# Query-tile shifts by VectorE over two banks, feed-forward weights in 42 slices, and two smaller reorderings in a three-phase decoder kernel

### What is the reference?

```python
# x (32, 64, 512), ctx (32, 64, 512)
x = layernorm(x + self_attention(x))            # 32 heads of 16, causal
x = layernorm(x + cross_attention(x, ctx))      # "linear" attention, below
x = layernorm(x + (silu(x @ Wg.T) * (x @ Wu.T)) @ Wd.T)   # 512 -> 1792 -> 512, fp16 weights

def cross_attention(q, k, v=k):                 # per batch: (c=64, n=512)
    qh, kh, vh = Wq @ q, Wk @ k, Wv @ v         # each (8 heads, 64, 512)
    qh = softmax(qh, over the 64 of a head) * 64 ** -0.5
    kh = softmax(kh, over the 512 positions)
    context = kh @ vh.T                         # per head, 64 x 64
    out = Wo @ (context.T @ qh) + bo
    return out / norm(out) * g * 8
```

### Which lines change?

It does five things.

1. All four query tiles of a pair are shifted by VectorE, and its maximum, its shift and its sum each take both banks (128x1024) in one instruction, as does ScalarE's exponential. The identity matmuls and the bf16 identity are gone. TensorE's waits for a free bank under keys 0, 1 and queries 2, 3 are now for the shift and no longer for the exponential.
2. The copy of key tile 0 out of the transposes' banks goes from VectorE to ScalarE; the exponential of query tile 3 is issued within its own pair.
3. The three feed-forward weights are loaded in 14 slices each, three slices behind the loads of a pair.
4. The first tile's diagonal keys are loaded by SyncE (5 heads) and ScalarE (3 heads); the split of the last weight of phase 1 comes later on both engines.
5. In the last feed-forward tile the last products are ordered by token tile, and each half is added, measured and stored by itself.

```diff
-                def max_q(i, n):
-                    for b in range(2):
-                        dve.wait_ge(p_done, 16 * i + 8 + 2 * n + b + 1)
-                        top = q_maxv[:, b, :] if n in vector_shifts else q_max[:, b, :]
-                        rows = proj_bank(n, b).rearrange("p (h d) -> p h d", d=HW)
-                        dve.tensor_reduce(top, rows, AX.X, ALU.max, negate=True).then_inc(qmax_done, 1)
-                        if n in vector_shifts:
-                            ...
+                def shift_q(i, n):
+                    dve.wait_ge(p_done, 16 * i + 8 + 2 * n + 2)
+                    dve.tensor_reduce(q_max[:, n % 2, :, :], proj_heads(n), AX.X, ALU.max, negate=True).then_inc(qmax_done, 1)
+                    dve.wait_ge(qmax_done, 4 * i + n + 1)
+                    dve.tensor_tensor(e_heads(n), proj_heads(n),
+                                      q_max[:, n % 2, :, :].unsqueeze(3).broadcast_to([P, 2, XH, HW]),
+                                      ALU.add).then_inc(shift_done, 1)
                 def sum_q(i, n):
-                    for b in range(2):
-                        ...
+                    dve.wait_ge(exp_done, 16 * i + 8 + 2 * n + 6)
+                    dve.tensor_reduce(q_sum[:, n, :, :], e_heads(n), AX.X, ALU.add).then_inc(sum_done, 1)
+                    dve.wait_ge(sum_done, 4 * i + n + 1)
+                    dve.reciprocal(q_inv[:, n, :, :], q_sum[:, n, :, :]).then_inc(inv_done, 1)
                 def exp_q(i, n):
-                    for b in range(2):
-                        ...
+                    act.wait_ge(shift_done, 4 * i + n + 5)
+                    act.activation(e[:, n, :, :], e[:, n, :, :], ACT.Exp).then_inc(exp_done, 2)
# TensorE
-                def shift_q(i, n):
-                    for b in (range(2) if n in tensor_shifts else ()):
-                        pe.wait_ge(qmax_done, 8 * i + 2 * n + b + 1)
-                        pe.matmul(proj_bank(n, b)..., identb[:, :], q_max[:, b, :]..., start=False, stop=True, ...)
                 def project_q(i, n):
+                    if n >= 2:
+                        pe.wait_ge(shift_done, 4 * i + n + 3)
                     for b in range(2):
-                        pe.wait_ge(exp_done, 16 * i + 8 + 2 * n + b + 1)
+                        if n < 2:
+                            pe.wait_ge(exp_done, 16 * i + 8 + 2 * n + b + 1)
# SyncE
-                for w, w_d in ffn_weights:
-                    sp.dma_start(w[:, :, :], w_d).then_inc(ffn_w_in, 16)
+                def load_ffn_weights(f):
+                    (wg, wg_d), (wu, wu_d), (wd, wd_d) = ffn_weights
+                    for w, w_d in ((wg, wg_d), (wu, wu_d)):
+                        sp.dma_start(w[:, :, bass.ds(f * P, P)], w_d[:, :, bass.ds(f * P, P)]).then_inc(ffn_w_in, 16)
+                    sp.dma_start(wd[:, bass.ds(f, 1), :], wd_d[:, bass.ds(f, 1), :]).then_inc(ffn_w_in, 16)
                 with sp.Fori(1, PAIRS - 1) as i:
                     load_next(i)
+                    load_ffn_weights(i - 1)
# first diagonal keys
-            diagonal(0)
+            diagonal(0, range(HC - 3))
# ScalarE
+            high_piece(6)
+            kq(0, 1, True)
+            act.wait_ge(kq_ready, 2)
+            act.wait_ge(zeros_ready, 1)
+            last_diagonal(range(HC - 3, HC - 1))
+            kq(0, 2)
+            last_diagonal(range(HC - 1, HC))
+            kq(0, 3)
+            high_piece(7)
# last feed-forward tile, VectorE
+                def last_rows(p):
+                    dve.wait_ge(tile_done, p + 1)
+                    dve.wait_ge(kept, 2 * NT)
+                    dve.tensor_tensor(y3[:, p:p + 1, :], down(p).unsqueeze(1), x[...], ALU.add).then_inc(y3_done, 1)
+                    dve.wait_ge(y3_done, 2 * NT + 1 + p)
+                    dve.bn_stats(row_stats[:, p, :], y3[:, p, :]).then_inc(y3_stats, 1)
+                    dve.wait_ge(y3_stats, 2 * NT - 1 + p)
+                    ins = dve.bn_aggr(moments[:, p, :], row_stats[:, p, :])
```

More of the change, by code:

```diff
@@ L32, in __init__ @@
         self.k_max, self.k_sum, self.k_inv = sb("k_max", [P, 4, 2, 1]), sb("k_sum", [P, 2, DC]), sb("k_inv", [P, 2, DC])
-        self.q_max, self.q_maxv = sb("q_max", [P, 2, XH], BF16), sb("q_maxv", [P, 2, XH])
+        self.q_max = sb("q_max", [P, 2, 2, XH])
         self.q_sum, self.q_inv = sb("q_sum", [P, 4, 2, XH]), sb("q_inv", [P, 4, 2, XH])
@@ L94, in low_part, with attention_phase @@
     return pool.tensor_tensor(split[rows], raw[rows], split[rows].bitcast(F32), ALU.subtract)
-def attention_phase(nc, semaphores, ps, ident, identb, zeroed, x_d, xT_d, wT_d, b_d, bo_d, bv_d, y1, stats, cross, xwT_d,
+def attention_phase(nc, semaphores, ps, ident, zeroed, x_d, xT_d, wT_d, b_d, bo_d, bv_d, y1, stats, cross, xwT_d,
                     xwv_d, xwoT_d, xbo_d, ctx_d):
@@ L191, in wait_xT, with diagonal @@
                     sp.wait_ge(low_ready, t + 1)
-            def diagonal(t):
+            def diagonal(t, heads=range(HC)):
                 sp.wait_ge(kq_ready, 4 * t + 2)
-                for h in range(HC):
+                for h in heads:
                     sp.dma_start(k_diag[HD * h:HD * h + HD, :, h % (HC // 2), :],
@@ L253, in attention_gpsimd @@
             pool.memset(ident[:, :], 0.0).then_inc(zeroed, 1)
-            pool.memset(identb[:, :], 0.0).then_inc(zeroed, 1)
+            pool.wait_ge(zeroed, 1)
+            pool.affine_select(out=ident[:, :], in_=ident[:, :], compare_op=ALU.not_equal, fill=1.0, base=0,
+                               pattern=[[-1, P]], channel_multiplier=1).then_inc(zeroed, 1)
             pool.wait_ge(zeroed, 2)
[L256 to L259, removed]
             def low_x(t):
@@ L370, in oT, with last_diagonal @@
                    .then_inc(oThi_ready, 1)
[L372 to L375, removed]
+            def last_diagonal(heads):
+                for h in heads:
+                    act.dma_start(k_diag[HD * h:HD * h + HD, :, h % (HC // 2), :],
+                                  kT[HD * h:HD * h + HD, :, :]).then_inc(kdiag_ready, 16)
+            kq(0, 0, True)
+            high_piece(6)
[7 more added lines that the diff above has]
+            high_piece(7)
             def round_cross_operand(n):
@@ L436, in attention_vector, with low_piece @@
                               ALU.subtract).then_inc(xTlow_ready[0], 1)
-            for i in range(len(pieces)):
+            def low_piece(i):
                 dve.wait_ge(w_hi_ready, i + 1)
@@ L440, in attention_vector @@
                                   ALU.subtract).then_inc(w_ready, 1)
+            for i in range(len(pieces) - 1):
+                low_piece(i)
             for s, n in ((t_done, 8), (masked_done, 2), (exp_done, 2), (probT_done, 2), (av_done, 2), (o_ready, 1),
@@ L529, in attention @@
                         normalise(t, 0)
+                if first:
+                    low_piece(len(pieces) - 1)
                 if early:
@@ L672, in attention @@
                 if first:
-                    pe.wait_ge(zeroed, 4)
+                    pe.wait_ge(zeroed, 2)
                 for u in range(4):
@@ L768, in proj_bank, with proj_heads, e_heads @@
             return ps[:, 2 * (s % 2) + b, :]
+        def proj_heads(s):
+            return ps[:, 2 * (s % 2):2 * (s % 2) + 2, :].rearrange("p b (h d) -> p b h d", d=HW)
+        def e_heads(s):
+            return e[:, s, :, :].rearrange("p b (h d) -> p b h d", d=HW)
         def t_bank(b):
@@ L838, in _ @@
                 load_next(0)
-                for w, w_d in ffn_weights:
-                    sp.dma_start(w[:, :, :], w_d).then_inc(ffn_w_in, 16)
+                def load_ffn_weights(f):
[3 more added lines that the diff above has]
+                    sp.dma_start(wd[:, bass.ds(f, 1), :], wd_d[:, bass.ds(f, 1), :]).then_inc(ffn_w_in, 16)
                 with sp.Fori(1, PAIRS - 1) as i:
                     load_next(i)
+                    load_ffn_weights(i - 1)
+                for f in range(PAIRS - 2, ffn_weights[2][0].shape[1]):
+                    load_ffn_weights(f)
             @block.gpsimd
@@ L851, in divide @@
                 def divide(i, n, b):
-                    pool.wait_ge(inv_done, 8 * i + 2 * n + b + 1)
+                    pool.wait_ge(inv_done, 4 * i + n + 1)
                     es = e[:, n, b, :].rearrange("p (h d) -> p h d", d=HW)
@@ L976, in iteration @@
                         split_ctx(i + 1)
+                    copy_k(i, 0)
                     exp_q(i, 0)
@@ L989, in iteration @@
                         split_x(i + 1)
+                    exp_q(i, 3)
                     copy_q(i, 0)
@@ L1022, in allow_first_passes @@
                 def allow_first_passes():
-                    for s, n in ((exp_done, 4), (tcopy_done[0], 1), (tcopy_done[1], 1), (y_ready, 1), (norm.sq_ready, 2),
+                    for s, n in ((exp_done, 4), (shift_done, 4), (tcopy_done[0], 1), (tcopy_done[1], 1), (y_ready, 1), (norm.sq_ready, 2),
```

(70 more changed lines are left out.)

34 lines of the change are left out of this document (2 added, 32 removed).

### Where does the old version spend its time?

One profiled execution on the slowest core, in us unless ns is written; L12 is line 12 of the kernel. 1 busy time (PEld: TensorE's weight loads), 2 busy tenths in 40 slices (PEclk: granted clock), 3 DMA queues, 4 the chain that ended last, 5 costly groups with the idle time before them and its releaser, 6 DMA issues. The chain is left out here.

```text
span 1043.6 us, 23509 instructions
## 1 busy us (share of the span) xinstructions
PE 1005.9 (96%) x8276; PEld 749.7 (72%) x8276; DVE 746.2 (72%) x1416; ACT 570.6 (55%) x1178; POOL 451.6 (43%) x428
## 2 busy tenths in 40 slices
PE   6999999999998799999999999997999999999996
PEld 5788988888876466666666666665777777777774
DVE  4564575466679699999999999997675685685633
ACT  5443433343467487777777777774344344434333
POOL 3452423242244345555445544555445444454221
PEclk9999999999999899999999999998999999999999
DMA  7322201211315422222212122200000000000001
GB/s 242 71 53 42 60 20 40 60 36 44 61 42 171 118 60 65 50 50 50 50 50 50 50 50 59 61 10 1 1 1 21 0 20 20 0 20 20 1 21 41
DMA packets 47682, 49.24 MB, mean 47 GB/s; under 512 B 21792, under 2 KB 31776, under 8 KB 47648
## 3 DMA queue, kind: packets, MB, share of 16 engines
q1 hardware_dynamic: 47648, 48.78, 17.8%
HBM read 31.99 MB, written 4.19 MB: 35 GB/s over the span
## 5 line engine op out<-in xcount | busy, mean ns | idle before, releaser
L854 POOL TENSOR_TENSOR e<-e,q_inv 128x512 f32<-128x512 f32 x128 | 130.9, 1043 | 134.7 <-DVE q_inv L1052 134.6
L1467 POOL TENSOR_TENSOR h_lo<-h,h_hi 128x256 f16<-128x256 f32 x112 | 77.3, 692 | 183.5 <-ACT h_hi L1513 182.3
L1258 PEld LDWEIGHTS ps<-ident,e 128*128 128x128 f32 x1024 | 116.3, 142 | 46.4 <-issue 23.8
L1258 PE MATMUL ps<-ident,e 128*128 128x128 f32 x1024 | 136.7, 277 | 10.7 <-ACT ekT L937 8.1
L280 POOL TENSOR_TENSOR prob<-prob,neg_max 128x512 f32<-128x512 f32 x64 | 65.4, 1043 | 180.5 <-DVE neg_max L475 180.5
L1509 ACT ACTIVATE gate<-ps 128x256 f32<-128x256 f32 x112 | 42.9, 383 | 173.7 <-PE ps L1689 173.6
L1614 DVE TENSOR_TENSOR h<-ps,gate 128x256 f32<-128x256 f32 x112 | 45.3, 404 | 102.9 <-ACT gate L1509 102.9
L1689 PE MATMUL ps<-x2T_hi,wg 128*128 128x256 f16 x448 | 105.3, 275 | 3.2 <-DVEq L1549 3.2
L1689 PE MATMUL ps<-x2T_lo,wg 128*128 128x256 f16 x448 | 105.3, 275 | 0.0
L1689 PE MATMUL ps<-x2T_lo,wu 128*128 128x256 f16 x448 | 104.6, 274 | 0.0
L1689 PE MATMUL ps<-x2T_hi,wu 128*128 128x256 f16 x448 | 104.6, 274 | 0.0
(11 more groups left out here) (201 smaller groups left out, 2485.9 us busy)
## 6 DMA issues: line engine op xcount, KB each, us to landing
c_raw<-in_ctx SPq DMA_DIRECT2D x32, 256.0 KB, 3.8
x_raw<-y SPq DMA_DIRECT2D x64, 128.0 KB, 2.3
xb<-in_x SPq DMA_DIRECT2D x8, 512.0 KB, 3.4
k_diag<-kT SPq DMA_DIRECT2D x64, 64.0 KB, 2.4
ctxT<-in_ctxT SPq DMA_DIRECT2D x32, 128.0 KB, 2.4
out<-result SPq DMA_DIRECT2D x8, 512.0 KB, 2.7
xT<-in_xT SPq DMA_DIRECT2D x7, 512.0 KB, 3.5
wg<-in_wgT SPq DMA_DIRECT2D x1, 1792.0 KB, 8.4
```

What stands on the lines that cost most here:

```text
L854: pool.tensor_tensor(es, es, q_inv[:, n, b, :].unsqueeze(2).broadcast_to([P, XH, HW]), ALU.mult)\
L1258: ins = pe.transpose(t_bank(b)[:, P * r:P * r + P], e[:, slot, b, P * r:P * r + P], ident[:, :])
L1467: pool.tensor_tensor(h_lo[:, f, :], h[:, f % 2, :], h_hi[:, f, :], ALU.subtract).then_inc(h_ready, 1)
```

### How long did it take before?

| quantity | value |
|---|---|
| median of 3 runs | 1044.52 us |
| profiled execution, its own time | 1045.48 us |
| span of its trace | 1043.6 us |
| TensorE (PE) busy | 1005.9 us, 96% |
| VectorE (DVE) busy | 746.2 us, 72% |
| ScalarE (ACT) busy | 570.6 us, 55% |
| GpSimd (POOL) busy | 451.6 us, 43% |
| mean granted TensorE clock | 0.987 of full |
| 400 to 480 us (phase 2): PE / DVE / ACT busy | 79.78 / 74.20 / 62.42 us of 80 |
| 330 to 360 us: PE busy, granted clock, DMA share, GB/s | 22.15 us of 30, 0.83, 0.67, 216 |
| one feed-forward weight (1792 KB), issue to landing | 8.4 us |
| wait of TensorE for the first `k_diag` load (in 10 to 60 us) | 2.3 us |
| last matmul starts; adds, then statistics of the last two rows of tiles on DVE | 1035.26 us; 1.29, 1.27 us |

### Faster or slower?

The kernel now needs 3.1% more time.

The changed kernel takes 1077.35 us (median of 4 runs, 1076.12 to 1077.66) where the kernel before took 1044.34 us on the same chip: ratio 1.031, 95% interval 1.0292 to 1.0328. It is 33 us slower; I had forecast 26 us faster.

What follows compares the result with a forecast made beforehand. The prediction took TensorE to bound phase 2's pairs; 12 us from sliced weights, 12 from dropped identity matmuls and 2 from first keys and last tile sum to 26 us, so about 1018 us, range 1009 to 1031.

Steps and rivals of the forecast that it cites:

- TensorE sets the pace: Phase 2: TensorE, busy 79.8 of 80 us, bounds a steady pair of about 24 us; VectorE, busy 74.2, waits for projections.
- The identity matmuls were priced at up to 19 us: Phase 2: removing 40 matmuls, 12.1 us of TensorE in ten pairs, saves 1.2 us a pair, at most 19 us in 16.
- VectorE ends near 22 us a pair, only just under TensorE's new 22.8, and 12 of 19 us remain.: Phase 2: added shifts are offset by savings on VectorE; some gain returns as waits, so 12 of 19 us count.
- Wide instructions also hand over later.: Phase 2 pairs: instructions over both banks release results later, so part of the 19 us gain returns as waits, leaving 12.
- The other side I named,: Phase 2 rival: longer chain per tile, TensorE waits over 1.5 us a pair, 16 pairs lose 27 us: 1046 us; slower 0.04.
- The sliced weights, 12 us.: Pair 1, 36.4 us against 24: slices behind each pair's loads remove the gap, about 12 us off, and should hide.
- First keys 1 us, last tile 1 us.: First diagonal keys: say 1 us of TensorE's 2.3 us wait; last tile: first add and statistics overlap matmuls, about 1 us.

### Why the forecast of 26 us faster became 33 us slower

The main cause: taking the shifts of query tiles 1 and 3 from TensorE and giving them to VectorE lengthened a serial chain of VectorE that closes the loop of a pair, from the maximum of query tile 1 to the copies that TensorE's next transposes wait for. With ScalarE's old order in both, the kernel took 1070.95 us with the two shifts on VectorE, 1023.00 us with them left out, and 1039.07 us with them on TensorE. So VectorE's two adds in each pair, 1.23 us each, cost 48 us in all, and TensorE's four small matmuls only 16 us; the move from one to the other cost about 32 us. The other parts nearly cancel: the changes outside a pair (sliced weights, first keys, last tile) win 10 us, the wide instructions and the moved key copy cost 6 us, and ScalarE's new order 6 us.

Point by point:

- **"TensorE sets the pace" of a pair.** Right for the kernel before: busy 239.3 of 240 us, no wait of note, 24.68 us a pair (I had said about 24, from a count over a window). It stopped being true with the change. The identity matmuls were priced at up to 19 us, from their busy time of 1.21 us a pair; with TensorE shifting tiles 1 and 3 a pair took 1.02 us more than with those shifts left out (25.11 for 24.09), and the kernel 16 us.
- **"VectorE ends near 22 us a pair, only just under TensorE's new 22.8, and 12 of 19 us remain."** This is the step that failed. First in size: VectorE went from 23.0 to 23.7 us busy a pair, up and not down; 0.46 us of the rise are its row scaling, which the change left alone but which now runs 1.68 us for 1.22. In narrow form two neighbouring reductions of 0.67 us each already overlapped (two took 1.24 to 1.29 us), so I had counted savings from durations that the starts did not show. Start to start, merging won 0.27 us for maximum and shift of tile 2 (2.61 to 2.34) and 0.25 us for a sum and reciprocal (1.66 to 1.41), while tiles 1 and 3 each got 1.19 us longer (tile 1 from 1.21 to 2.40). Second, and worse, in kind: I compared sums of busy time. The pace is set by a loop through both engines, in which VectorE works without a gap from the maximum of tile 1 to the key maximum. That stretch was 10.33 us before and 11.65 us after (idle 0.31 and 0.26 us of it, just before the key maximum), and 9.13 us with the two shifts left out. The prediction had no term for it. An engine 87% busy held one that was 91% busy.
- **ScalarE's order had no term in the prediction.** The exponential of query tile 3 moved ahead of the copy of query tile 0, so a copy whose data were ready stood behind one that waited for the shift of tile 3. In the kernel before this order alone cost 19 us (1062.22 for 1043.22). In the changed kernel undoing it gives back only 6 us, as TensorE's next wait, 1.72 us, is for VectorE's own late copy.
- **What a wait brings with it.** Behind the wait of 2.37 us the granted clock was 0.50 for 3 us, in each of six steady pairs looked at, and 0.94 on average where it had been 1.00. I had seen such a drop in pair 1 and did not ask whether a smaller wait in every pair would bring it back. With ScalarE's old order put back, pairs at full clock took 26.60 us and pairs with a drop 27.55 us, which prices a drop at about 0.95 us.
- **"Wide instructions also hand over later."** In the changed kernel the wide forms do no harm: with maxima, shifts, exponentials and sums taken by bank again it took 1087.39 us, 10 us more. With the two shifts given back to TensorE, width and the moved key copy together still cost a net 0.43 us a pair (25.11 us for 24.68), and TensorE waits twice 0.30 us there for an exponential; which of them does it stays open.
- **The other side I named,** a longer chain per tile for which TensorE waits over 1.5 us in every pair, had the right kind of mechanism, though it named the width and not the added shifts as what lengthens the chain, and 1.5 us a pair and 1046 us were too small (2.6 us and 1077), and 0.04 was too little chance for it.
- **The sliced weights, 12 us.** Right in mechanism, too large: in a kernel with only the sliced weights, the split first keys and the last tile by halves, pair 1 went from 36.4 to 26.5 us, 9.9 us, since it still takes 1.8 us more than a steady one. The slices did hide: a steady pair there is 24.68 us as before. The three parts won 10 us together (1032.98 for 1043.22).
- **First keys 1 us, last tile 1 us.** The first came out larger: the wait for the diagonal keys fell from 2.3 to 0.4 us and the first transposes of phase 1 start 3.9 us earlier (34.06 to 30.19), 2.7 us in the kernel with only the three parts outside a pair. About 1 us of the 3.9 is clock: behind the old wait the granted clock was 0.50 in 28.3 to 30.2 us, and the twelve projection matmuls that follow took 3.93 us, where they take 2.95 us now. Which of its two edits does it, the two engines or the later split, was not separated. The last was right: phase 3 is 1.0 us shorter.

The Trainium skill, Perfetto Trace Analysis, section Identifying the Most-Contended Engine, says to optimize the engine with the highest occupancy first, and judges TensorE by the share of its peak rate that the matmuls reach and by the busy share of its weight loads, not by the busy share of its matmuls. In 240 us of the changed kernel the weight loads were busy 154.6 us and VectorE 208.6 us, so by weight loads VectorE is the one, and the runs agree: two adds fewer on VectorE gave 48 us. In the kernel before, weight loads also put VectorE ahead (223.9 us against 159.4), while TensorE showed no wait of note in that stretch. The busy shares alone did not say what one more add would cost. What the Trainium skill, Perfetto Trace Analysis, says under Optimization Strategy, to find the gaps of the engine in question and what ends them, led here to the 2.37 us and from there to VectorE's chain.

### What carries over to other kernels?

Before moving work from a full engine to one with a few per cent to spare, follow the loop of one iteration through all engines and price the work by the stretch that has no gap in it; a busy share says nothing of that. Price merged instructions by their starts in the timeline, not by their durations, as unmerged neighbours may already overlap. In a static in-order program, put an instruction whose inputs are ready ahead of one that waits, and ask of every wait that a change may bring whether the TensorE clock falls behind it: here it did behind 2.37 us in each pair and did not behind 1.45 us.

### What did the runs show of the hardware?

- A wait of 2.37 us in a loop whose TensorE is otherwise full was followed by granted clock 0.50 for about 3 us, in each of six steady pairs. Waits of 1.45 us, one a pair, left it at 1.00 (the kernel before with only ScalarE's new order). With waits of 0.60 and 1.72 us in one pair (the changed kernel with ScalarE's old order) it fell in some pairs and not in others.
- VectorE's `y<-y` row scaling, unchanged in form, took 0.50 us where GpSimd ran nothing beside it (kernel before, at 344.00 us), 1.22 us in every steady pair before and 1.68 us after. In both kernels it starts while GpSimd's `c_split` runs and ends 0.29 us after it (before: 499.01 + 2.37 = 501.38 and 501.67; after: 504.19 + 2.37 = 506.56 and 506.85). After the change it starts earlier in GpSimd's instruction, 0.98 us behind its start in place of 1.44, and so lasts longer. Before, then after:

```profile
499.01 2.37 POOL L94 TENSOR_TENSOR c_split<-c_raw,c_split 64x1024 fp32r<-64x1024 f32 x1 [3.44 <-ACT c_split L911]
500.45 1.22 DVE L1056 TENSOR_SCALAR y<-y,ln_scale,ln_shift  x1
```

```profile
504.19 2.37 POOL L94 TENSOR_TENSOR c_split<-c_raw,c_split 64x1024 fp32r<-64x1024 f32 x1 [3.69 <-ACT c_split L939]
...
505.17 1.68 DVE L1072 TENSOR_SCALAR y<-y,ln_scale,ln_shift  x1
```

  The Trainium skill, SBUF — State Buffer, section Terms, describes a port pair that VectorE and GpSimd share, where the one that comes second is blocked until the other's instruction ends. The trace agrees for this pair of instructions. It was not the cause here: it ends at 506.85 us, before TensorE starts the projection of tile 1 at 506.98, and VectorE's next maximum waits for that projection.
